# Output projection of attention with integer weights, computed transposed in blocks of one head, scaled and added by VectorE

**Profile.** The page is one execution under the profiler, slowest core; times in us unless marked ns, Lnnn a source line. Parts: engine busy times, 40 slices in busy tenths (PEclk is TensorE's granted clock), DMA queues, the critical chain, the costliest instruction groups (busy, mean ns, idle before and its releaser), DMA issues. The chain is left out here.

```text
span 1275.2 us, 19623 instructions
## 1 busy us (share of the span) xinstructions
PE 1168.0 (92%) x6848; PEld 982.3 (77%) x6848; DVE 885.7 (69%) x1516; ACT 618.7 (49%) x1344; POOL 618.2 (48%) x474
## 2 busy tenths in 40 slices
PE   3679999999999999999999999999998698899997
PEld 2467888888888888888888888888886587678786
DVE  6869658866886688667866786678677775654534
ACT  2246555655565556455645564557454364224221
POOL 2568437744774476447644764466354345401100
PEclk9789999999999999999999999999999899899999
DMA  5224212321232123212311231124133220222222
GB/s 207 66 65 120 66 43 58 108 59 43 59 108 59 42 59 108 58 43 69 106 52 42 75 103 47 42 67 109 42 92 107 56 87 9 71 75 75 62 75 91
DMA packets 50877, 93.20 MB, mean 73 GB/s; under 512 B 7820, under 2 KB 8076, under 8 KB 50780
## 3 DMA queue, kind: packets, MB, share of 16 engines
q1 hardware_dynamic: 50780, 91.94, 25.0%
HBM read 68.72 MB, written 2.23 MB: 56 GB/s over the span
## 5 line engine op out<-in xcount | busy, mean ns | idle before, releaser
L700 ACT CAST pT_hi<-ps 128x512 fp32r<-128x512 f32 (+3 forms) x384 | 172.0, 483 | 245.8 <-PE ps L1182 245.0
L705 ACT ACTIVATE probs<-ps,neg_max 128x256 f32<-128x256 f32 (+7 forms) x256 | 191.6, 748 | 84.9 <-DVE neg_max L860 83.9
L860 DVE TENSOR_REDUCE neg_max<-ps 128x1 f32<-128x256 f32 (+7 forms) x256 | 190.5, 745 | 54.1 <-PE ps L1173 53.6
L855 DVE TENSOR_TENSOR pT_lo<-ps,pT_hi 128x512 fp32r<-128x512 f32 (+3 forms) x384 | 200.3, 549 | 35.3 <-ACT pT_hi L700 34.1
L1219 PE MATMUL ps<-pT_hi,v_hi 128*128 128x256 f32 x640 | 191.3, 299 | 4.5 <-DVE pT_lo L855 4.5
L1221 PE MATMUL ps<-pT_hi,v_lo 128*128 128x256 f32 x640 | 180.8, 282 | 0.0
L1220 PE MATMUL ps<-pT_lo,v_hi 128*128 128x256 f32 x640 | 180.3, 282 | 0.0
L1182 PE MATMUL ps<-ident,probs 128*128 128x128 f32 x1152 | 170.1, 275 | 10.3 <-DVE pT_lo L855 7.9
L819 DVE SCALAR_TENSOR_TENSOR q_raw<-ps,s_cols,q_raw 128x512 f32<-128x512 f32 x192 | 142.6, 743 | 51.9 <-PE ps L1149 51.1
L580 POOL TENSOR_TENSOR ctx_lo<-ctx_full,ctx_hi 128x512 fp32r<-128x512 f32 x63 | 87.2, 1384 | 177.1 <-ACT ctx_hi L724 177.0
L1182 PEld LDWEIGHTS ps<-ident,probs 128*128 128x128 f32 x1152 | 126.0, 141 | 17.0 <-issue 8.9
(11 more groups left out here) (190 smaller groups left out, 2540.6 us busy)
## 6 DMA issues: line engine op xcount, KB each, us to landing
w_int<-in_wjobs SPq DMA_DIRECT2D x80, 256.0 KB, 3.6
gates<-q_raw SPq DMA_DIRECT2D x128, 128.0 KB, 2.3
z<-r_scratch SPq DMA_DIRECT2D x63, 256.0 KB, 3.6
raw<-in_ffn SPq DMA_DIRECT2D x28, 384.0 KB, 3.1
w_scale<-in_sjobs SPq DMA_DIRECT2D x32, 256.0 KB, 3.3
k_sined<-k_raw SPq DMA_DIRECT2D x32, 128.0 KB, 2.3
pT_hi_place<-in_x SPq DMA_DIRECT2D x3, 1024.0 KB, 10.0
out<-acc SPq DMA_DIRECT2D x8, 256.0 KB, 3.0
```

What stands on the lines that cost most here:

```text
L700: act.copy(turned_parts(n, j0, nj)[0], chunk_view(n, c, nj)).then_inc(turn_hi, 1)
L705: act.activation(probs_view(n), scores_view(n), ACT.Exp, bias=neg_max[:, n % 2:n % 2 + 1], scale=-1.0, accum_out=row_sum[:, unit % 2, t:t ...
L855: dve.tensor_tensor(lo, chunk_view(n, c, nj), f32(hi), ALU.subtract).then_inc(turn_lo, 1)
L860: dve.tensor_reduce(neg_max[:, n % 2:n % 2 + 1], view, AX.XY if len(view.shape) == 3 else AX.X, ALU.min).then_inc(min_ready, 1)
```

**Timings so far.**

| what | value |
|---|---|
| median of 3 runs | 1277.07 us (1276.41 to 1277.89) |
| profiled execution, its time / its span | 1276.94 us / 1275.2 us |
| TensorE matmul busy | 1168.0 us (92%) |
| VectorE busy | 885.7 us (69%) |
| ScalarE busy | 618.7 us (49%) |
| GpSimd busy | 618.2 us (48%) |
| mean granted TensorE clock | 0.981 of full |

**Reference program.**

```python
def _dequant_matmul(x, qw, scales):                      # ZERO = 8, GS = 128
    w = (qw.astype(jnp.float32) - ZERO) * jnp.repeat(scales, GS, axis=0)
    return x @ w
...
ctx = jnp.einsum('bhqk,bhkd->bhqd', attn, v)             # causal softmax before it
ctx = ctx.transpose(0, 2, 1, 3).reshape(b, s, NH * HD)
return _dequant_matmul(ctx, qw_o, scales_o)              # (1024, 4096) @ (4096, 512)
...
x = x + ga * _L0_attn_ref(h, ...)
h = _layernorm(x, axis=-1) * (1 + cb) + sb
x = x + gb * _L0_ffn_ref(h, ...)
```

**Modification.** The output weights are cast to integers less 8, as the other weights are, on GpSimd; the dequantisation, the split and the loads of spread scales are gone. For each unit, that is one head and 512 tokens, the output is made transposed: four blocks of 128 output columns by 512 tokens, each from two matmuls (the integer weight with the high and with the low part of the context). VectorE multiplies each block by its column of scales and adds it to a transposed sum in SBUF. Two blocks go with each unit of the first 512 tokens and six with each of the last 512, in the banks CTX, PROJ and a key/value bank; 13 blocks are left for the end of the loop. There some blocks are copied by ScalarE and added by GpSimd, and TensorE turns the sums back. The product of probabilities and values is issued in halves so that a block can go between them. The last transposed reciprocals go to another bank, the order of weight loads changes, and the second normalisation's first sums move.

```diff
-OUT_EARLY = ((1, 3), (2, 1), (2, 3), (3, 1))
-OUT_LATE = ((5, 3), (6, 1), (6, 3), (7, 1))
...
+def block_slots(g, u, t):
+
+    if g + 1 < NKV and u < HPG:
+        return {2: [("KV", "DVE")], 3: [("CTX", "DVE")]}.get(t, [])
+    if u < HPG:
+        return {2: [("PROJ", "DVE")], 3: [("CTX", "DVE")]}.get(t, [])
+    if g + 1 == NKV and u == UNITS - 1:
+        return {1: [("PROJ", "DVE")], 3: [("CTX", "DVE"), ("PROJ", "DVE")]}.get(t, [])
+    if t == 1:
+        return [("PROJ", "DVE"), ("PROJ", "DVE")] if g + 1 == NKV and u == UNITS - 3 else []
+    return [("CTX" if t == 3 else "PROJ", "DVE"), ("PROJ", "DVE")]
...
-            return {first: [(0, 0, 2 * half - 2)], 2: [(1, 0, 2 * half)]}.get(t, [])
+            return {first: [(0, 0, half - 1), (0, half - 1, 2 * half - 2)], 2: [(1, 0, half), (1, half, 2 * half)]}.get(t, [])
...
-            def dequant(job):
...
-                dve.scalar_tensor_tensor(out=w_full[:, :], in0=w_int[:, slot, :], scalar=-ZERO,
-                                         in1=w_scale[:, :], op0=ALU.add, op1=ALU.mult).then_inc(w_dequant, 1)
+            def block_sum(k, bank):
+                dve.wait_ge(block_ready, k + 1)
+                wait_block_summed(dve, block_before(k))
+                dve.scalar_tensor_tensor(out=out_sums(k), in0=bank, scalar=out_scale(k), in1=out_sums(k),
+                                         op0=ALU.mult, op1=ALU.add).then_inc(block_summed, 1)
...
-            def out_add(number, tile, src):
-                dve.wait_ge(out_ready, number + 1)
...
-                dve.tensor_tensor(acc[:, tile, :], src, acc[:, tile, :], ALU.add).then_inc(out_added, 1)
...
-                if n - 1 in outs:
-                    out_add(*outs[n - 1], out_bank(n - 1))
+                for k, bank, engine in BLOCKS_AT.get(n - 1, ()):
+                    if engine == "DVE":
+                        block_sum(k, BANKS[bank])
...
-            def project_out(i, out):
-
-                q = slice(i % TPB * P, (i % TPB + 1) * P)
-                for h in range(HPG):
-                    pe.matmul(out, ctx_hi[:, h, q], wo_hi[h][:, :], start=(h == 0), stop=False)
-                    pe.matmul(out, ctx_hi[:, h, q], wo_lo[h][:, :], start=False, stop=False)
-                    mm = pe.matmul(out, ctx_lo[:, h, q], wo_hi[h][:, :], start=False, stop=(h == HPG - 1))
-                mm.then_inc(out_ready, 1)
+            def out_block(k, bank):
+
+                unit, block = k // KT, k % KT
+                h, c = unit % HPG, slice(block * P, (block + 1) * P)
+                if block == 0:
+                    pe.wait_ge(ctx_lo_done, unit + 1)
+                    wait_weight(pe, (unit // UNITS, "O", h))
+                pe.matmul(bank, wo[h][:, c], ctx_hi[:, h, :], start=True, stop=False)
+                pe.matmul(bank, wo[h][:, c], ctx_lo[:, h, :], start=False, stop=True).then_inc(block_ready, 1)
...
+            def turn_out(i, bank):
+
+                half, at = i // TPB, i % TPB
+                if at == 0:
+                    for block in range(KT):
+                        wait_block_summed(pe, (NU - (1 if half else HPG + 1)) * KT + block)
+                for block in range(KT):
+                    mm = pe.transpose(bank[:, block * P:(block + 1) * P],
+                                      acc[:, TPB + half * KT + block, at * P:(at + 1) * P], ident[:, :])
+                mm.then_inc(out_turned, 1)
...
-                for side, j0, j1 in pv_parts(n):
+                parts = pv_parts(n)
+                for k, (side, j0, j1) in enumerate(parts):
+                    if k and len(blocks) > 1:
+                        out_block_at(n, blocks[0][0], blocks[0][1])
...
                     times_v(unit - 1, side, j0, j1)
...
-                if n in outs:
...
-                    project_out(outs[n], out_bank(n))
+                for k, bank, _ in blocks[1 if parts and len(blocks) > 1 else 0:]:
+                    out_block_at(n, k, bank)
```

More of the change, by code:

```diff
@@ new lines, with all_blocks @@
+BLOCKS_LATE = HPG * 3
+NBLOCKS = NU * KT
+def all_blocks():
+    blocks, at = [], {}
+    for n in range(NT):
+        slots = block_slots(n // TILES, n // TPB % UNITS, n % TPB)
+        for i, (bank, engine) in enumerate(slots):
+            number = all_blocks_upto(n) + i - BLOCKS_LATE
+            if number >= 0:
+                at.setdefault(n, []).append((number, bank, engine))
+                blocks.append((number, engine))
+    first = len(blocks)
+    blocks += [(number, "DVE" if number % 2 else "ACT") for number in range(first, NBLOCKS)]
+    return blocks, at, first
@@ new lines, in all_blocks_upto, with block_before, early_query @@
+def all_blocks_upto(n):
+    return sum(len(block_slots(k // TILES, k // TPB % UNITS, k % TPB)) for k in range(n))
+BLOCKS, BLOCKS_AT, TAIL_BLOCK = all_blocks()
+BLOCK_ENGINE = [engine for _, engine in BLOCKS]
+BLOCK_RANK = [BLOCK_ENGINE[:k].count(BLOCK_ENGINE[k]) for k in range(NBLOCKS)]
+assert [number for number, _ in BLOCKS] == list(range(NBLOCKS))
+def block_before(k):
+    unit = k // KT
+    return k - (1 if unit % HPG else HPG + 1) * KT
+def early_query(n):
+    return any(bank == "PROJ" for _, bank, _ in BLOCKS_AT.get(n, ()))
@@ new lines, in proj_uses @@
+def proj_uses():
+    uses = []
+    for n in range(NT):
+        query = [("Q", n // TPB + AHEAD_Q, n % TPB)] if n // TPB + AHEAD_Q < NU else []
+        blocks = [("O", k, 0) for k, bank, _ in BLOCKS_AT.get(n, ()) if bank == "PROJ"]
+        tokens = [("A", 2 * (n % TPB // 2) + i, 0) for i in range(2)] if n // TPB == NU - 1 and n % TPB in (0, 2) else []
+        uses += query + blocks + tokens
+    return uses + [("O", k, 0) for k in range(TAIL_BLOCK, NBLOCKS) if TAIL_BANK[k - TAIL_BLOCK] == 7]
@@ L160, in load_tiles @@
     for number in range(10, len(JOBS_LIST)):
-        back = 1 if JOBS_LIST[number][1] == "O" and JOBS_LIST[number - 1][1] == "O" else 2
-        at.setdefault(JOB_TILE[JOBS_LIST[number - back]] + 1, []).append(number)
+        at.setdefault(JOB_TILE[JOBS_LIST[number - 2]] + 1, []).append(number)
     return at
@@ L175 @@
 LOAD_AT = load_tiles()
[L176 to L181, removed]
+CAST_RANK = {_job: _rank for _rank, _job in enumerate(JOBS_LIST)}
 JOB_ROW = {"K": JWK, "V": JWV, "Q": JWQ, "O": JWO}
@@ L201, in attention_phase @@
         wq, q_places = [x[0] for x in q_parts], [x[1] for x in q_parts]
[L202 to L205, removed]
+        wo = [sbuf(f"wo{h}", [P, H], F32R) for h in range(HPG)]
+        w_int, o_scaled = sbuf("w_int", [P, 2, H], I32), sbuf("o_scaled", [P, 2, QB])
         s_cols = sbuf("s_cols", [P, KT, NKV * JOBS])
@@ L272, in attention_phase @@
             sem(n) for n in ("side_done", "ctx_scaled", "ctx_hi_done", "ctx_lo_done"))
[L273 removed]
+        block_ready, block_summed, block_copied, block_added = (
+            sem(n) for n in ("block_ready", "block_summed", "block_copied", "block_added"))
+        out_turned, out_scaled, out_copied = sem("out_turned"), sem("out_scaled"), sem("out_copied")
         mod2_loaded = [sem(f"mod2_loaded{kt}") for kt in range(KT)]
@@ L330, in wait_turn_bank, with out_sums, out_scale, wait_block_read @@
                 eng.wait_ge(turn_lo, CHUNKS_UPTO[number] + chunk + 1)
-        def out_bank(n):
-            return KV_BANK[1] if n % TILES < TILES // 2 and n // TILES + 1 < NKV else PROJ
+        def out_sums(k):
+            unit = k // KT
+            return acc[:, TPB + unit % UNITS // HPG * KT + k % KT, :]
+        def out_scale(k):
+            unit, block = k // KT, k % KT
+            row = unit // UNITS * JOBS + JWO + unit % HPG
+            return s_cols[:, block, row:row + 1]
+        def wait_block_read(eng, k):
+            if BLOCK_ENGINE[k] == "DVE":
+                eng.wait_ge(block_summed, BLOCK_RANK[k] + 1)
+            else:
+                eng.wait_ge(block_copied, BLOCK_RANK[k] + 1)
+        def wait_block_summed(eng, k):
+            if k < 0:
+                eng.wait_ge(acc_zeroed, 1)
+            elif BLOCK_ENGINE[k] == "DVE":
+                eng.wait_ge(block_summed, BLOCK_RANK[k] + 1)
+            else:
+                eng.wait_ge(block_added, BLOCK_RANK[k] + 1)
+        def wait_proj(eng, use):
+            at = PROJ_USES.index(use)
+            if at == 0:
+                eng.wait_ge(n1_z, NB * KT)
+                return
+            kind, number, kt = PROJ_USES[at - 1]
+            if kind == "Q":
+                wait_q_part(eng, number, kt)
+            elif kind == "O":
+                wait_block_read(eng, number)
+            else:
+                eng.wait_ge(out_scaled, number + 1)
         def pv_parts(n):
@@ L376, in wait_weight, with split_units @@
         def wait_weight(eng, job):
[L377 to L396, removed]
+            eng.wait_ge(w_cast, CAST_RANK[job] + 1)
+        def split_units(n):
+            unit, t = n // TPB, n % TPB
+            return [unit - 2] if t == 1 and unit >= 2 else []
         def piece_at(n):
@@ L624, in _ @@
                 if t == 2:
```

(163 more changed lines are left out.)

102 lines of the change are left out of this document (37 added, 65 removed).

**After the run.** The edit cost 4.0% of the run time.

The kernel became slower: 1329.19 us (1327.86 to 1329.5, 4 runs) against 1277.48 us of the kernel before in the same session, a ratio of 1.0403 (95% interval 1.0385 to 1.0421). The profiled execution has a span of 1326.0 us, 50.8 us more than before. TensorE's busy time fell by 15.4 us (from 1168.0 us) and its idle time rose by 66.2 us (107.2 to 173.4), which makes the 50.8; VectorE took on about as much as was foreseen.

A forecast was written before the change was run, and what follows sets the result against it. The prediction took TensorE as the loop's limit (busy 802.9 of 847 us). From 1277 us it subtracted 37 us net of matmuls and 5 us at the end, with waits even, giving 1235 us, range 1208 to 1262 us.

The forecast's parts named there:

- 256 matmuls at 0.22 to 0.23 us go away, 58 us, nearly all on the path: Attention loop, TensorE: output matmuls fall from 768 to 512, freeing about 58 us, nearly all on the path.
- 192 more starts of a chain cost 0.11 us each, 21 us: Output matmuls on TensorE: 64 chains of twelve become 256 of two; the extra first-matmul starts give back about 21 us.
- VectorE, 88% busy by the estimate, can still follow: Loop, VectorE: 717 us of work against some 816 us TensorE still needs, 88% busy instead of 73%, with less slack.
- I take these as even: Loop: new TensorE waits on VectorE through the shared PSUM bank cancel ended waits for q_raw (0.28 us in one row).
- the 37 us expected: Loop, TensorE: net saving left when the extra chain starts, 21 us, are taken from the 58 us of removed matmuls.
- The way to slower that was named: Each of 256 blocks waits 0.28 us for VectorE to empty its bank: 72 us more, near 1312 us; slower overall 0.11.
- the shorter end of the attention part is worth 5 us: End of the attention part: 26 block matmuls replace 48, saving some 5 us.

**Why the prediction was wrong.**

The prediction was 1235 us (1208 to 1262), and the kernel took 1329.19 us against 1277.48 us before. The main cause is the projection bank of PSUM. In the last 512 tokens' units TensorE puts four query quarters and five output blocks in turn through one bank, and each may start only when the one before it has been read. The readers run their own programs in order. The worst was ScalarE, which reads the first query quarter only after two casts and an exponential: the quarter was complete at 680.2 us, ScalarE began to read at 682.60 us although it had idled before the casts, and TensorE stood still for 1.19 us. With that one read moved ahead of the casts, and nothing else, the kernel took 1280.43 us: 49 of the 52 us lost. In the kernel before nothing but the next quarter, a tile later, waited for this read, and the late reader cost 8.9 us in the whole run; in the kernel after, the block behind it alone waited 40.9 us. The second reader is VectorE, for whose sums on the blocks the next query quarter waits: with these sums cut to 32 of 512 columns as well the kernel took 1226.42 us, and with all of VectorE's work kept, but these blocks taken out of the turn, 1248.09 us. So most of the gain that had been foreseen was lost in the same bank. The Trainium skill states ("PSUM — Partial Sum Buffer", section "Engine vs sequencer instructions") that the queues of ScalarE and VectorE are strictly first in, first out and that matmuls start in program order. The trace agrees: ScalarE's read waited behind the exponential with its data ready, and the products that TensorE still had to do, which need no part of that bank, waited behind the block.

Point by point:

- **That 256 matmuls at 0.22 to 0.23 us go away, 58 us, nearly all on the path.** The count and the distance hold (0.23 to 0.24 us between the starts of like matmuls), and the work is saved: with ScalarE's read moved ahead TensorE was busy for 914.8 us of the loop, against 949.0 us before. What was missed is where they go away. In a steady group all were in the first half; in the second half 48 matmuls in four chains became 48 matmuls in 24 blocks, so that half lost nothing and took the new starts and waits. The first half went from 56.4 to 52.3 us, the second from 70.2 to 80.7 us with 427 matmuls recorded in both.
- **That 192 more starts of a chain cost 0.11 us each, 21 us.** The term is of the right kind but was counted too high, from a chain that had just waited. In the timelines the 256 matmuls that begin a block hold 0.29 us on average before the next one starts (0.31 to 0.34 us behind most waits and transposes, 0.23 to 0.26 us behind most products of probabilities and values); in the kernel before the 256 that begin a head's part of a chain held 0.25 us. That is about 10 us.
- **That VectorE, 88% busy by the estimate, can still follow.** It holds as far as it goes. The work was sized about rightly (720.6 us with 211 blocks from 153 to 1050 us, against 717 us with 212), and with the same VectorE work but without the turns in the bank the kernel took 1248.09 us, so VectorE was not the limit. But a share of busy time doesn't say how soon an engine reads a bank. With the sums cut to 32 of 512 columns the kernel took 1275.38 us, 54 us less, although VectorE was busy for only 75% of a unit of the last 512 tokens (15.5 of 20.7 us, before the cut). The Trainium skill ("Perfetto Trace Analysis", section "Optimizing Scalar/DVE Operations") speaks of ScalarE and VectorE that are not saturated and yet cause bubbles on other engines; the 54 us agree.
- **"I take these as even", new waits against old ones: this is the step that failed.** TensorE's idle time in a steady group rose from 4.9 us (127.1 - 122.25) to 13.75 us (133.5 - 119.75), and in the whole loop from 58.8 to 118.6 us. These 60 us outweigh the 37 us expected. Of those TensorE's busy time in the loop shows 17 us (949.0 to 931.75), with the clock at half behind a wait in six of the eight groups, and 34 us with ScalarE's read moved, where these dips are gone. In its sum the prediction listed the old waits with numbers and the new ones with none, and it looked for them at VectorE alone; it did not follow the first query quarter to the engine that reads it. The gains of the two edits, 49 us with ScalarE's read first and 54 us with the sums cut, add: with both the kernel took 1226.42 us, 103 us less than 1329.19 us. What the change is worth without its new waits lies by these runs between 30 us (1248.09 us, VectorE's work whole and the turns taken out) and 52 us (1226.42 us, where VectorE has less to do than the change asks for). The 37 us of the sum lie between the two, but no run has the whole output without the turns.
- **The way to slower that was named**, every block waiting 0.28 us for VectorE, 1312 us, came close in time, in part by luck: the blocks had 28 waits for ScalarE, 40.9 us in all and up to 3.5 us long, where 256 short ones for VectorE were named. The waits for VectorE's block sums were mostly those of the query quarters, 40 of them with 24.3 us.
- **That the shorter end of the attention part is worth 5 us.** The end grew by 8.9 us (202.9 to 211.8 us behind the last row minimum), and it stayed at 212.1 to 212.5 us in all four experiments. The prediction counted 26 block matmuls against 48 and left out the 32 transposes that turn the sums back: behind the last row minimum TensorE's records show 848 matmuls and transposes, against 840 before. The last 16 of them wait 4.7 us for GpSimd's addition of a block that ScalarE copied, and take 3.45 us. This is read from the two traces; no run changed the end alone.

One thing stays open: how the units of the first 512 tokens, of which the first in a group took 16.2 us in place of 14.0, would run with fewer sums of VectorE and the whole output. Cutting the sums shortened the first four units of a group from 52.3 to 50.2 us.

**What to carry to other kernels.**

Before a matmul is put into a bank that others use, list the uses of that bank in TensorE's order with the engine that reads each, and look in that engine's program at what stands before the read: the price is the time until the reader gets there, not the length of the read. Moving a read ahead of work that can wait can be worth more than the work that a change removes: here one line was worth 49 us, and the change took 34 us off TensorE's busy time in the loop with that line moved. And take a saving apart by stage before it is added up: an average over units hid that one half of each group lost no matmul and took the new waits.

**What was not expected of the hardware.**

- In six of the eight groups TensorE waited 2.08 us for ScalarE in the first unit of the last 512 tokens, with an earlier wait of about 1.7 us, for VectorE, some 5 us before, and behind it the granted clock fell to 0.50 (1.2 GHz) for about 3 us. Behind the waits of 1.19 us in the next three units it stayed at 1.00 (2.4 GHz). With the 2.08 us gone and the 1.7 us still there the clock stayed at 1.00, and the unit was 3.3 us shorter.
- VectorE's scale-and-add on 128x512 took 744 ns whether the source was a PSUM bank or the sum in SBUF. With 32 columns in place of 512 it took 0.26 us on average over a set of which a few were whole.
